# The sums of a half placed three halves behind its T in TensorE's order, where they stood two behind

**Trace summary.** How to read it: one execution, slowest core, us unless ns; L and a number is a source line. 1 busy time by engine, 2 the same in 40 slices (tenths; PEclk the granted TensorE clock), 3 DMA queues, 4 the chain that set the end, 5 groups by cost and what they waited for, 6 DMA issues and landing times.

```text
span 605.3 us, 21350 instructions
## 1 busy us (share of the span) xinstructions
PE 575.4 (95%) x10144; PEld 176.9 (29%) x10144; DVE 563.4 (93%) x496; ACT 12.1 (2%) x19; POOL 510.4 (84%) x123
## 2 busy tenths in 40 slices
PE   7998999899899989998999899899989998999896
PEld 3222322233232323222322233232323222332221
DVE  4988999899899989998999899899989998999895
ACT  0000000000000000000000000000000000000000
POOL 2857899599689978997799879689977998799865
PEclk9999999999999999999999999999999999999999
DMA  8998610000500010004400001530100402340010
GB/s 291 403 408 303 247 54 15 19 11 19 188 19 11 21 44 18 19 19 156 182 19 15 20 11 54 184 128 11 54 15 11 159 19 68 131 146 2 1 38 36
DMA packets 23510, 54.06 MB, mean 89 GB/s; under 512 B 2304, under 2 KB 11008, under 8 KB 23424
## 3 DMA queue, kind: packets, MB, share of 16 engines
q1 hardware_dynamic: 20832, 47.98, 22.4%
q10 hardware_dynamic: 2592, 4.72, 2.1%
HBM read 47.97 MB, written 4.72 MB: 87 GB/s over the span
## 4 chain that ended last, share of the span: by engine, by line
POOL 83%; DVE 9%; PE 4%; DMA 1%; POOLq 1%; SPq 1%; issue 0%; ACT 0%; ACTq 0%; DVEq 0%
POOL prod L237 83%; DVE prod L352 9%; PE rps L305 2%; PE tps L251 2%; DMA mult<-x_multipliers 1%; POOLq L97 1%; SPq L164 0%; ACT sums L210 0%; SPq L163 0%; SPq L144 0%; SPq L140 0%; ACTq L212 0%; DVEq L350 0%
## 5 line engine op out<-in xcount | busy, mean ns | idle before, releaser
L237 POOL TENSOR_TENSOR prod<-prod 128x2048 f32<-128x2048 f32 x112 | 509.5, 4595 | 87.0 <-DVE prod L352 87.0
L352 DVE TENSOR_TENSOR prod<-tps,mult 128x1024 f32<-128x1024 f32 x464 | 526.5, 1215 | 32.8 <-PE tps L251 30.1
L251 PE MATMUL tps<-xs,weights 64*32 64x512 f32 x7680 | 462.4, 592 | 2.7 <-DMA xs<-x_t 1.3
L251 PEld LDWEIGHTS tps<-xs,weights 64*32 64x32 f32 x7680 | 128.6, 106 | 309.4 <-DVE prod L352 210.5
L305 PE MATMUL rps<-prod,ones_quad 64*32 64x512 f32 x1792 | 120.3, 592 | 21.2 <-POOL prod L237 20.5
L305 PEld LDWEIGHTS rps<-prod,ones_quad 64*32 64x32 f32 x1792 | 32.3, 106 | 90.4 <-issue 47.8
L352 DVE TENSOR_TENSOR prod<-tps,xs 128x1024 f32<-128x1024 f32 x32 | 37.6, 1217 | 2.0 <-PE tps L251 1.8
L305 PE MATMUL rps<-prod,ones_pair 64*32 64x512 f32 x384 | 25.4, 589 | 0.0
L210 ACT ACTIVATE sums<-rps 128x512 f32<-128x512 f32 x18 | 10.8, 599 | 590.0 <-PE rps L305 586.2
L259 PE MATMUL tps<-xs,weights 64*32 64x512 f32 x256 | 15.4, 589 | 0.0
L305 PEld LDWEIGHTS rps<-prod,ones_pair 64*32 64x32 f32 x384 | 7.6, 107 | 13.0 <-issue 13.0
(11 more groups left out here) (1 smaller groups left out, 0.1 us busy)
## 6 DMA issues: line engine op xcount, KB each, us to landing
mult<-x_multipliers SPq DMA_DIRECT2D x21, 1024.0 KB, 8.2
xs<-x_t SPq DMA_DIRECT2D x31, 512.0 KB, 13.8
weights<-w_t SPq DMA_DIRECT2D x56, 128.0 KB, 2.1
sums_t<-sums ACTq DMA_DIRECT2D x18, 256.0 KB, 2.1
mult<-x_multipliers SPq DMA_DIRECT2D x4, 256.0 KB, 4.7
weights<-w_t SPq DMA_DIRECT2D x12, 64.0 KB, 1.8
xs<-x_t SPq DMA_DIRECT2D x2, 256.0 KB, 4.2
```

The lines of the kernel that those rows point to most:

```text
L237: nc.gpsimd.tensor_tensor(into, into, other, ALU.add).then_inc(added, 1)
L251: last = nc.tensor.matmul(tps[32 * q:32 * q + 32, buf, row, :], weights[E * row:E * row + E, slot, at:at + 32], x_part(row, k, b, c), star ...
L352: nc.vector.tensor_tensor(into, tps[:, i % TBUF], multiplier(job, h, b, c), ALU.mult).then_inc(prod_ready, 1)
```

**Old kernel.**

| | before |
|---|---|
| median of three runs | 607.57 us |
| profiled execution, time | 607.04 us |
| its span in the profile | 605.3 us |
| granted TensorE clock | 0.999 |
| TensorE matmul busy | 575.4 us (95%) |
| VectorE busy | 563.4 us (93%), 496 instructions |
| GpSimd busy | 510.4 us (84%) |
| chain that ended last | GpSimd L237 83%, VectorE L352 9%, TensorE L305 2% |

**Task.**

```python
row, col = np.triu_indices(32, k=1)
p = x[:, row]            # x: (2048, 32, 64)
q = x[:, col]
out = jnp.einsum('bni,oni,bno->bn', p, kernel, q)   # kernel: (64, 496, 64)
```

**Change tried.** One constant. In TensorE's loop the sums of half m - 3 now come behind the T of half m, where those of m - 2 came; the last three halves' sums stand at the end, where two stood.

```diff
-SUM_LAG = 2
+SUM_LAG = 3
```

**After the run.** Change in run time: -3.5%.

The changed kernel takes 586.32 us (median of four runs, 586.17 to 586.93), against 607.59 us for the kernel before on the same chip. The ratio is 0.9647, 95% interval [0.9631, 0.9663]: 21.3 us less. The profiled execution took 586.17 us with a span of 584.4 us, 20.9 us under the 605.3 of before; the granted TensorE clock is 0.999 in both.

The account below looks back on a forecast made before the run. The prediction took VectorE to bound the kernel, 563.4 us busy of 605.3. From 607.6 us it took off 25.7 of waits and added back 3.3, giving 585.2; it predicted 585.3 us, range 583.5 to 590.

Parts of the forecast that it names:

- What bounds the kernel: Whole kernel: VectorE holds it, 563.4 us busy of a 605.3 us span, never stopping while only quads run.
- The main cause: TensorE around pair or diag jobs: a quad half's sum stands 1.71 us for GpSimd's add; VectorE idles 25.7 us in all.
- the tighter reuse of `prod0`: VectorE overwriting `prod0` right behind the sum four halves back: no wait expected; otherwise 619 us, chance of slower 0.02.
- What the eleven places would keep: At eleven places between quads, TensorE's two sums beside four chunks leave VectorE some 0.3 us idle each, 3.3 us together.

**Why the prediction was right.**

The prediction was 585.3 us (range 583.5 to 590), and the kernel took 586.32: a gain of 21.3 us, where 22.4 were forecast.

What bounds the kernel: right. VectorE has 563 us of products to make in a span of 605.3 us before and 584.4 us after, and makes them without a break in rows of quads, before and after (48 products in 54.39 us). The time lay in what happens around the eleven pair or diag jobs.

The main cause: right. TensorE works in program order, and two halves after the last quad half it came to the sum of that half 1.7 us before GpSimd's add of it had ended, with the next T queued behind; VectorE then ran dry for 2.1 us. Three halves behind, a whole quad half of T (four chunks) comes first and the add is over in time. This is shown, not only argued: with the order of before and GpSimd's add cut to half its length (a part of the sums left out) the kernel took 585.33 us, as little as with the change, and the eleven places cost 6.4 us (counted as told below), against 7.0 with the change and 27.9 in the kernel before. With the change, the waits of TensorE's matmuls for GpSimd ahead of the sums went from 20.5 us to 1.0, in the tail. With only the eleven late sums moved the kernel took 596.74 us: these waits were down to 1.9 us here too, but two sums then stood side by side at each place and cost about 10.0 us of their own.

That nothing new would come from the tighter reuse of `prod0`: right. No wait of that kind stands in the trace after; the one stand for GpSimd left is that of the last quad's add, which was there before.

What the eleven places would keep, 0.3 us each from TensorE's two extra sums: right in size, but incomplete. Counted from start to start of VectorE's products (the time around a job, less 1.131 us, the pace in rows of quads, for each product), 0.3 us is what most of them cost now (4.8 us for four products that take 4.52). The same count gives 27.9 us for the kernel before, where the gaps that the timeline prints add up to 25.7, and 7.0 us after, where 3.3 were forecast. The errors of 2.2 and 3.7 us have opposite signs in the gain and leave 1.5 us of the span.

The second of these errors sits in the prediction's term for what is left, 0.3 us at each of eleven places. It was too small by 3.7 us, and the part that was missed has two causes. The larger is a wait that the old one had hidden: the multipliers for the next group are reloaded only when the last product of the group is made, and only one diag job lies between. The load lands 6.2 us after its issue, now about 1.5 us late in two places, 3.0 us in all; in the kernel before it had landed 0.9 and 0.8 us before VectorE, held up by the other wait, took its product. With those diag jobs moved two quad jobs earlier on top of the change both waits vanished and the kernel took 583.67 us; the same move without the change gave 607.24 us, against 607.52 us for the kernel before in the same runs, no difference clear of noise. The smaller is a coincidence of places: where a group of 16 sums ends at a pair or diag job, TensorE's next sum comes only two T chunks later, finds ScalarE still copying `rps`, and adds 0.3 to 0.4 us; this fell on two places, 0.7 us in all.

By the Trainium skill, page "Perfetto Trace Analysis", section "Optimization Strategy", one looks for the gaps on the engine that one optimizes for and for the semaphore that each waits on. The trace agrees: VectorE has eleven gaps of 2.0 to 2.2 us, and each names TensorE's T as what ended it. The releaser printed at a gap is only the last one to come, though; at the first of the two reloads the multipliers had come only 0.9 us earlier.

**What to carry to other kernels.**

Where an in-order engine consumes what a slower chain of engines makes, fix the distance by the shortest stretch of work that can lie between, not by the usual one: two halves were enough in rows of quads and too few wherever those two halves were pair or diag halves, and one more place of lag cost nothing because the buffer for it was already there. Before forecasting what a removed wait gives back, look up the arrival of the second-latest thing at the same point, loads above all. And keep such deferred work evenly spaced: moving only the offending eleven sums put two side by side and gave back half of the gain (596.74 us, against 586.32 with all sums moved).

**What the runs showed of the hardware that was not expected.**

Short gaps are missing from the printed idle times. The timeline of the changed kernel prints no gap at most pair jobs, yet the four products there take 4.8 us from start to start (209.66 to 214.49) against 4.52 in a row of quads; only the count from start to start closes the balance (20.9 us less at the places for 20.9 us less of span).

ScalarE's two copies of `rps`, 0.60 us each with 0.42 between them, take about 1.7 us from the last sum of a group until TensorE may write the next. With two chunks of T between the two sums, VectorE idled 0.4 to 0.5 us; with none, in the kernel that had two sums side by side, 2.4 to 2.5 us.
